# A graph-attention layer stack on one core: one chunk of rows in 64 fetched by SyncE, and the weights of the self messages in PSUM

## What was changed

Three things.

1. Of the groups 18, 34, 50, ... 402 (a period of AHEAD = 16 groups, at place AT = 2 in it) the last chunk of the four is no longer gathered by GpSimd. SyncE's program, now called send and run in the GCN stage too, does it. bring loads the 128 row numbers of that chunk from src in HBM into one partition of SBUF (ahead_idx, two buffers). fetch loads eight of them a turn into registers and issues eight DMAs of one row each, from the table into one partition of ahead (two buffers); over 16 turns that makes 128. push waits for all 128 and for the buffer in the ring, and copies ahead into the chunk of rows with one DMA, counted by the semaphore pushed. Who needs the rows of such a group waits for pushed as well.
2. The loops that pace writes hold AHEAD = 16 turns in place of 4 on GpSimd, ScalarE, TensorE and VectorE, and 32 on SyncE. Group numbers and the values waited for are worked out accordingly (landed gives the value of rows_in at which a group's gathers are in).
3. The 4 weights of each self message are first copied to a new PSUM buffer, own (a copy of 128 x 392), and the multiplication in place reads them from there.

The diff, without the lines in which only RING * i became AHEAD * i and the arguments passed through:

```diff
+AHEAD, AT = 16, 2
+BURST = P // AHEAD
...
+    B.update(ahead=T.sb("ahead", [P, 2, width]), ahead_idx=T.sb("ahead_idx", [1, 2, P], I32))
...
+    pushed, ahead_free = M.sem(L + "pushed"), M.sem(L + "ahead_free")
+
+    def landed(i, c):
+
+        turn, rest = CH * AHEAD // RING, CH * (c // RING + 1)
+        if c % RING == AT % RING and not (isinstance(i, int) and AHEAD * i + c < AHEAD + AT):
+            turn, rest = turn - 1, rest - (c // AHEAD + (c % AHEAD >= AT) - 1)
+        return 16 * turn * i + 16 * rest
+
+    def ahead(i, c):
+
+        return c % AHEAD == AT and not (isinstance(i, int) and AHEAD * i + c < AHEAD)
+
+    idx_in = [M.sem(f"{L}ahead_idx_in{b}") for b in range(2)]
+    ahead_in = [M.sem(f"{L}ahead_in{b}") for b in range(2)]
 
     def gather(pool):
         def group(i, c):
-            g = RING * i + c
+            j, g = c % RING, AHEAD * i + c
             pool.wait_ge(idx_staged, g + 1)
             wait(pool, rows_used, g - 3)
             pool.sem_inc(begun, 1)
-            for k in range(CH):
-                pool.indirect_dma_start(B["rows"][:, c, k, :], None, table,
-                                        bass.IndirectOffsetOnAxis(ap=B["idx"][:, c, k:k + 1], axis=0)
-                                        ).then_inc(rows_in[c], 16)
-        pace(pool, NG, [(group, 0)], RING)
-
-    def send_mods(sp):
-        def group(i, c):
-            g = RING * i + c
+            for k in range(CH - ahead(i, c)):
+                pool.indirect_dma_start(B["rows"][:, j, k, :], None, table,
+                                        bass.IndirectOffsetOnAxis(ap=B["idx"][:, j, k:k + 1], axis=0)
+                                        ).then_inc(rows_in[j], 16)
+        pace(pool, NG, [(group, 0)], AHEAD)
+
+    def send(sp):
+        regs = [sp.alloc_register(f"{L}sp_row{r}") for r in range(BURST)]
+        own = AT % RING
+        count = (NG - 1 - AT) // AHEAD
+
+        def known(n):
+
+            return not isinstance(n, int) or n < count
+
+        def mods(i, c):
+            j, g = c % RING, 2 * AHEAD * i + c
             wait(sp, hot_built, g - 3)
-            sp.dma_start(B["mod"][:, c, :], mod_rows[one(g), :].to_broadcast([P, GE])).then_inc(mod_in[c], 16)
-        pace(sp, NG, [(group, 0)], RING)
+            sp.dma_start(B["mod"][:, j, :], mod_rows[one(g), :].to_broadcast([P, GE])
+                         ).then_inc(mod_in[j], 16)
+
+        def bring(i, c):
+
+            n, b = 2 * i + c // AHEAD, c // AHEAD % 2
+            if c % AHEAD == 0 and known(n):
+                at = (AHEAD * n + AHEAD + AT) * GE + (CH - 1) * P
+                sp.dma_start(B["ahead_idx"][0:1, b, :], src[bass.ds(at, P)].rearrange("(a e) -> a e", a=1)
+                             ).then_inc(idx_in[b], 16)
+
+        def fetch(i, c):
+
+            n, b, part = 2 * i + c // AHEAD, c // AHEAD % 2, c % AHEAD
+            if not known(n):
+                return
+            if part == 0:
+                wait(sp, pushed, 16 * (n - 1))
+                sp.sem_inc(ahead_free, 1)
+                sp.wait_ge(idx_in[b], 16 * (i + c // AHEAD // 2 + 1))
+                sp.sem_inc(ahead_free, 1)
+            sp.load(regs, B["ahead_idx"][0:1, b, part * BURST:(part + 1) * BURST])
+            for r in range(BURST):
+                p = part * BURST + r
+                row = sp.snap(regs[r], min_val=0, max_val=S.N - 1)
+                sp.dma_start(B["ahead"][p:p + 1, b, :], table[bass.ds(row, 1), :]).then_inc(ahead_in[b], 16)
+
+        def push(i, c):
+
+            n, b = 2 * i + c // AHEAD, c // AHEAD % 2
+            if c % AHEAD == AT - 1 and known(n):
+                sp.wait_ge(ahead_in[b], 16 * P * (i + c // AHEAD // 2 + 1))
+                sp.sem_inc(ahead_free, 1)
+                wait(sp, rows_used, AHEAD * n + (AHEAD + AT - 3))
+                sp.dma_start(B["rows"][:, own, CH - 1, :], B["ahead"][:, b, :]).then_inc(pushed, 16)
+        pace(sp, NG, ([(mods, 0)] if gat else []) + [(bring, AHEAD), (fetch, 0), (push, -AHEAD)], 2 * AHEAD)
...
-            wait(act, rows_in[j], 64 * (i + c // RING))
+            j, g = c % RING, AHEAD * i + c
+            used = c - RING
+            wait(act, rows_in[j], landed(i, used))
+            if ahead(i, used):
+                wait(act, pushed, 16 * (i + used // AHEAD))
...
-                pe.wait_ge(rows_in[j], 64 * (i + c // RING + 1))
+                pe.wait_ge(rows_in[j], landed(i, c))
+                if ahead(i, c):
+                    pe.wait_ge(pushed, 16 * (i + c // AHEAD))
...
-            dve.wait_ge(rows_in[j], 64 * (i + c // RING + 1))
+            dve.wait_ge(rows_in[j], landed(i, c))
+            if ahead(i, c):
+                dve.wait_ge(pushed, 16 * (i + c // AHEAD))
...
+            own = T.ps("ps_own")[:, 0:S.NW * HEADS].rearrange("p (w h) -> p w h", h=HEADS)
...
+                    dve.tensor_copy(own, K["feat"][:, 0:S.NW, FEAT:ROW]).then_inc(begun, 1)
+                    dve.wait_ge(begun, 2)
                     body = K["feat"][:, 0:S.NW, 0:FEAT].rearrange("p w (h f) -> p w h f", h=HEADS)
-                    dve.tensor_tensor(body, body, K["feat"][:, 0:S.NW, FEAT:ROW].unsqueeze(3).to_broadcast(
-                        [P, S.NW, HEADS, HID]), ALU.mult).then_inc(begun, 1)
-                    dve.wait_ge(begun, 2)
+                    dve.tensor_tensor(body, body, own.unsqueeze(3).to_broadcast([P, S.NW, HEADS, HID]),
+                                      ALU.mult).then_inc(begun, 1)
+                    dve.wait_ge(begun, 3)
                 either(dve, fast["dve"], slow["dve"])
 
-            if gat:
-                @block.sync
-                def _(sp):
-                    either(sp, fast["send_mods"], None)
+            @block.sync
+            def _(sp):
+                either(sp, fast["send"], None)
```

More of the change, by code:

```diff
@@ L684, in weights, with fast_edges @@
     return B["weight"][b][:, 0:CH * HEADS].rearrange("p (c h) -> p c h", c=CH)
-def fast_edges(L, M, K, S, B, table, mod_rows, width, gat):
+def fast_edges(L, M, K, S, B, src, table, mod_rows, width, gat):
     NG = S.NG
@@ L722, in stage @@
         def stage(i, c):
-            j, g = c % RING, RING * i + c
-            wait(act, rows_in[j], 64 * (i + c // RING))
+            j, g = c % RING, AHEAD * i + c
[3 more added lines that the diff above has]
+                wait(act, pushed, 16 * (i + used // AHEAD))
             act.copy(B["idx"][:, j, :], at1(K["src_t"], g)).then_inc(idx_staged, 1)
@@ L738, in weigh @@
         def weigh(i, c):
-            g = RING * i + c
+            g = AHEAD * i + c
             act.wait_ge(logit_step, 4 * g + 4)
@@ L743, in weigh @@
             act.activation(B["msg"][:, c % 2, :, FEAT:ROW], B["logit"][:, c % 2, :, :], ACT.Exp).then_inc(weighed, 1)
-        pace(act, NG, [(weigh, 2), (stage, RING + 2)] if gat else [(stage, RING)], RING)
+        pace(act, NG, [(weigh, 2), (stage, RING + 2)] if gat else [(stage, RING)], AHEAD)
     def pe_program(pe):
         def look(i, c):
-            j, g, b = c % RING, RING * i + c, c % 2
+            j, g, b = c % RING, AHEAD * i + c, c % 2
             pe.wait_ge(hot_built, g + 1)
@@ L773, in total @@
             mm.then_inc(summed, 1)
-        pace(pe, NG, [(total, 1), (look, 3)] if gat else [(total, 0)], RING)
+        pace(pe, NG, [(total, 1), (look, 3)] if gat else [(total, 0)], AHEAD)
     def dve_program(dve):
@@ L780, in add @@
         def add(i, c):
-            g, b = RING * i + c, c % 2
+            g, b = AHEAD * i + c, c % 2
             if c % RING == 0:
@@ L799, in hots @@
                 wait(dve, near_made, g - 3)
-                dve.wait_ge(mod_in[j], 16 * (i + c // RING + 1))
+                dve.wait_ge(mod_in[j], 16 * (AHEAD // RING * i + c // RING + 1))
                 dve.tensor_scalar(B["hot_t"][:, j, :], B["mod"][:, j, :], K["part"][:, 0:1], None, ALU.is_equal)
@@ L826, in dve_program @@
         steps = [(messages, 1), (add, -1), (logits, 2), (hots, 3)] if gat else [(add, 0), (hots, 3)]
-        pace(dve, NG, steps, RING)
-    return dict(gather=gather, send_mods=send_mods, act=act_program, pe=pe_program, dve=dve_program)
+        pace(dve, NG, steps, AHEAD)
+    return dict(gather=gather, send=send, act=act_program, pe=pe_program, dve=dve_program)
 def general_buffers(T, gat):
@@ L969, in any_edges, with build_edges @@
     return dict(gather=gather, act=act_program, pe=pe_program, dve=dve_program)
-def build_edges(nc, L, M, K, S, table, mod_rows, width, gat, flag):
+def build_edges(nc, L, M, K, S, src, table, mod_rows, width, gat, flag):
     with ExitStack() as scope:
@@ L979, in build_edges @@
             B["weight"] = [G["ps_rel"], G["ps_as"]]
-        fast = fast_edges(L, M, K, S, B, table, mod_rows, width, gat)
+            own = T.ps("ps_own")[:, 0:S.NW * HEADS].rearrange("p (w h) -> p w h", h=HEADS)
+        fast = fast_edges(L, M, K, S, B, src, table, mod_rows, width, gat)
         slow = any_edges(L, M, K, S, B, G, table, width, gat)
@@ L1538, in build_gnn @@
```

(4 more changed lines are left out.)

## What the kernel has to compute

```python
# GCN (64 columns)
norm = dinv[src] * dinv[dst]
out = segment_sum(h[src] * norm[:, None], dst, n)
# GAT (4 heads of 64 columns)
e = alpha_s[src] + alpha_d[dst]
e = where(e > 0, e, NEG_SLOPE * e)
w = exp(e - emax[dst])
att = w / segment_sum(w, dst, n)[dst]
out = segment_sum(att[:, :, None] * h[src], dst, n)
```

## Baseline

| | us |
|---|---|
| median of 3 runs | 8609.02 |
| lowest, highest | 8606.26, 8611.03 |
| the profiled execution | 8589.99 |
| its span | 8588.2 |
| GpSimd busy in the span | 5478.2 |
| VectorE busy | 4903.7 |
| TensorE busy (matmul) | 4918.6 |
| ScalarE busy | 1670.4 |

### One profiled run, no edit

How to read it: one execution, slowest core, us unless ns; L and a number is a source line. 1 busy time by engine, 2 the same in 40 slices (tenths; PEclk the granted TensorE clock), 3 DMA queues, 4 the chain that set the end, 5 groups by cost and what they waited for, 6 DMA issues and landing times. The chain is left out here.

```text
span 8588.2 us, 116637 instructions
## 1 busy us (share of the span) xinstructions
PE 4918.6 (57%) x24735; PEld 3874.5 (45%) x24736; DVE 4903.7 (57%) x12102; ACT 1670.4 (19%) x7079; POOL 5478.2 (64%) x5451
## 2 busy tenths in 40 slices
PE   3433333333365666666666756666666652469994
PEld 2333333333343444444444534444444442449994
DVE  7722222222236777777777877777777777853335
ACT  3400000000021111111111611111111112353331
POOL 0177777777736777777777077777777767605552
PEclk9999999999986777777777777777787776559997
DMA  5411111111124555555555245555555540212226
GB/s 187 156 26 26 26 26 26 26 26 26 26 58 110 133 132 133 133 133 133 133 132 131 65 117 132 133 133 133 133 133 132 133 111 28 93 53 70 70 70 211
DMA packets 489094, 834.64 MB, mean 97 GB/s; under 512 B 120075, under 2 KB 333320, under 8 KB 482374
## 3 DMA queue, kind: packets, MB, share of 16 engines
q0 software_dynamic: 232576, 551.37, 25.4%
q1 hardware_dynamic: 243156, 269.74, 10.7%
q10 hardware_dynamic: 13298, 12.80, 0.4%
HBM read 751.38 MB, written 82.11 MB: 97 GB/s over the span
## 5 line engine op out<-in xcount | busy, mean ns | idle before, releaser
L707 POOL DMA_INDIRECT gat_rows<-gat_table,gat_idx x3328 | 3202.1, 962 | 1040.6 <-issue 900.9
L771 PE MATMUL gat_ps_sum<-gat_msg,gat_hot 128*128 128x260 f32 x6656 | 2401.7, 523 | 1097.0 <-DVE feat L790 1092.5
L771 PEld LDWEIGHTS gat_ps_sum<-gat_msg,gat_hot 128*128 128x128 f32 x6656 | 1645.5, 259 | 1471.9 <-DVE gat_msg L824 1114.5
L707 POOL DMA_INDIRECT gcn_rows<-gcn_table,gcn_idx x1664 | 1570.7, 944 | 857.7 <-issue 505.1
L771 PE MATMUL gcn_ps_sum<-gcn_rows,gcn_hot 128*128 128x64 f32 x3328 | 809.4, 425 | 1295.0 <-issue 945.8
L771 PEld LDWEIGHTS gcn_ps_sum<-gcn_rows,gcn_hot 128*128 128x128 f32 x3328 | 740.9, 328 | 1363.6 <-issue 1363.6
L790 DVE SCALAR_TENSOR_TENSOR feat<-gcn_ps_sum,in_first,feat 128x64 f32 x416 | 118.1, 284 | 1637.9 <-PE gcn_ps_sum L771 1637.9
L814 DVE TENSOR_TENSOR gat_logit<-gat_rows,gat_near 128x16 f32<-128x16 f32 x832 | 147.8, 178 | 1129.6 <-DMA gat_rows<-gat_table,gat_idx 1121.4
L756 PEld LDWEIGHTS gat_ps_near<-gat_tab,gat_hot_t 128*128 128x128 bf16 x6656 | 267.5, 102 | 897.6 <-issue 738.7
L756 PE MATMUL gat_ps_near<-gat_tab,gat_hot_t 128*128 128x24 bf16 x6656 | 312.6, 178 | 540.1 <-DVE gat_hot L802 536.2
L802 DVE TENSOR_TENSOR gat_hot<-gat_count,mod_t 128x512 f32<-128x512 f32 x832 | 566.4, 681 | 0.0
(11 more groups left out here) (319 smaller groups left out, 6975.8 us busy)
## 6 DMA issues: line engine op xcount, KB each, us to landing
gat_mod<-mod_rows SPq DMA_DIRECT2D x832, 128.0 KB
gi_mods<-mod_rows SPq DMA_DIRECT2D x52, 1024.0 KB, 4.6
gat_rows<-gat_table,gat_idx POOLq DMA_INDIRECT x3328
gcn_rows<-gcn_table,gcn_idx POOLq DMA_INDIRECT x1664, 2.4
gat_table<-feat SPq DMA_DIRECT2D x28, 910.0 KB, 4.2
mix_rows<-y_rows SPq DMA_DIRECT2D x98, 256.0 KB, 5.1
xn_rows<-ffi_z SPq DMA_DIRECT2D x7, 1792.0 KB, 6.7
out_dram<-feat ACTq DMA_DIRECT2D x48, 256.0 KB
```

The source lines that it names most:

```text
L707: pool.indirect_dma_start(B["rows"][:, c, k, :], None, table, bass.IndirectOffsetOnAxis(ap=B["idx"][:, c, k:k + 1], axis=0)).then_inc(rows ...
L771: mm = pe.matmul(B["ps_sum"][b][:, 0:width], B["hot"][:, j, k, :], rhs, start=(k == 0), stop=(k == CH - 1))
```

## Timing with the edit

Faster: a run takes 1.4% less time than it did.

The changed kernel takes **8485.99 us** (median of 4 executions, 8483.22 to 8491.02) against 8609.17 us for the kernel before on the same chip: a ratio of 0.9858 (95% interval 0.9841 to 0.9875), 123 us less. Measured once more in a later session (called a1), beside the kernels of the experiments, it was 0.9866 (0.985 to 0.9883), 8478.18 against 8593.86, 116 us less; that the parts add had let me expect 110 to 116 there, and that they help one another over 120. The forecast was 8488, inside 8470 to 8650.

A forecast was written before the change was run, and what follows sets the result against it. GpSimd's gather issue rate was taken to bound the three edge stages. 93.8 us from moved gathers, nothing for SyncE and 28.0 from PSUM weights made 121.8 off 8589.99: forecast 8468 profiled, 8488 as median, range 8470 to 8650.

The forecast's parts named there:

- The bound: GpSimd's gather issue rate, one each about 1.25 us, sets the time of all three edge stages, about 6600 us.
- Part 1: 25 gathers fewer on GpSimd per edge stage: 31.3 us saved in each gat stage, 31.2 in gcn, 93.8 together.
- Part 2: SyncE's fetching work per 16 groups: 75.2 us against GpSimd's 78.9, so 3.7 us to spare and no cost.
- I am wrong if VectorE waits for the mod rows: Stated sign of failure on VectorE: its wait for mod rows (on L801) was forecast as nothing.
- rival B: SyncE slightly over its period in gat stages, a row of 0.484 to 0.51 us; 0.50 gives 8558; chance 0.11.
- Rival C: SyncE outright the bound through one-row DMAs in gat stages, from 0.51 us a row; 8763 at 333 ns; chance 0.20.
- The wait in push: SyncE's wait for messages three groups back costs nothing; mod rows queued behind it are wanted about 10 us later.
- The rule on instruction fetch: Longer loops may refetch code at the branch back, about 2.3 us; inside the slack on SyncE and VectorE.
- rival D: GpSimd pays an instruction fetch for its longer loop: 172 us more, 8660; chance 0.04.
- Part 3: Gat stage starts, own weights in PSUM: first gathers run at once, seventeenth 14.0 us earlier, 28.0 us over two stages.
- Rival E: At the gat stage starts the gathers still wait for the self-message multiplication: 8516; chance 0.05.
- 20 us a stage if nothing but their number counted: Upper side given for the gain at each gat stage start, if only the number of gathers counted.

## Review

### Why the prediction was right, step by step

**The bound.** Right. GpSimd's beat did not change, and the gathers taken from it, 50 in the gat stages and 25 in the gcn stage, make most of the gain; the starts of the gat stages make the rest. The clearest case is the gcn stage: 31.2 us forecast, 31.3 in the trace and 30.0 alone.

**Part 1.** In each gat stage the forecast of 31.3 us was some 3 too high: of a1's 41.6 the start takes 13.2 (below), which leaves 28.4. Of the missing, 1.9 is SyncE, by the kernel with half the loads; about one microsecond I can't place.

**Part 2.** The conclusion, that SyncE costs next to nothing, was right; the sum behind it was wrong, and that so little came of it was luck. By the forecast's own sign ("I am wrong if VectorE waits for the mod rows") this part failed. The rows cost less than I had, and all the rest more. The rows and their spacing, in the first trace of after:

```profile
L767 SPq DMA_DIRECT2D gat_ahead<-gat_table x6400: 224/228/298, 2592.8 to 6862.8; - x194
L763 SPq TENSOR_LOAD <-gat_ahead_idx x800: 684/717/946, 2591.9 to 6858.9; - x160
L742 SPq DMA_DIRECT2D gat_mod<-mod_rows x832: 327/359/592, 2590.9 to 6923.8; - x167
```

```profile
3381.99 3.53 SPq L767 DMA_DIRECT2D gat_ahead<-gat_table  x8
3388.82 0.37 SPq L742 DMA_DIRECT2D gat_mod<-mod_rows  x1
3389.52 0.25 SPq L750 DMA_DIRECT2D gat_ahead_idx<-in_src_dram  x1
3391.04 3.61 SPq L767 DMA_DIRECT2D gat_ahead<-gat_table  x8
3394.92 0.36 SPq L742 DMA_DIRECT2D gat_mod<-mod_rows  x1
3396.21 3.21 SPq L767 DMA_DIRECT2D gat_ahead<-gat_table  x8
3399.67 0.50 SPq L776 DMA_DIRECT2D gat_rows<-gat_ahead  x1
```

Eight rows in 3.20 us, the last 0.23 of it: one each 0.425 us, not 0.454, 54.4 us a period in place of 58.1. The mod row and the load of eight registers take 1.28 us of a 4.68 us turn, 20.5 us a period in place of 15.7; the load alone is 0.72 where I had 0.38, from loads of one and four registers. To 74.9 us comes what I had only as a rule against it: rows end at 3385.52 and the next turn's mod row is issued at 3388.82, 3.3 us for 0.2 elsewhere, at SyncE's loop end once in 32 groups, so 1.55 us a period. Some turns have eight rows in 3.53 us and not 3.20, because one row of theirs starts 0.32 us late: 66 times between 3000 and 4500 us, 1.1 us a period. Index load and push with their waits are about 2 us. 79.75 less 74.9 leaves 4.9 for all of these, where the sum had 1.4. So there was no 3.7 us to spare but 0.85 too much, and what kept that off the time was the slack, which I had put at 20 us a stage in rival B and which the line above puts at 16. **Rival B's mechanism is what happened**, though not by its cause, a dearer row, and at its lowest price: (0.85 x 25 - 20) x 2 = 2.5 us by its formula, 3.7 in a1 and nothing in the first trace. Rival C decides where it said: sixteen rows more make SyncE the bound and the kernel slower than before.

The wait in push cost nothing, as forecast: SyncE waits there 13.1 us in the first gat stage, 10.4 of them before 3000 us, and no wait of VectorE names the push.

**The rule on instruction fetch.** The queues that fetch instructions moved 539 packets where the earlier trace rows has 64. VectorE waited 3.0 us, 22 times, once in 16 groups, and SyncE 3.3 us once in 32 groups; the nearest row had given 2.3. The rule of the Trainium skill, "Runtime: NRT & Kernel Launch", Instruction fetch mechanics, agrees in direction, with those numbers. GpSimd showed nothing (its longest "issue" gap is 0.3 us, above; a1 has a few of up to 2.8, but only late in the gat stages, where SyncE is behind, and the kernel with half the loads has none), and the kernel with longer loops alone has a ratio of 1.0: rival D is out. That SyncE's gaps are code being fetched was not isolated by a run, but the first trace of after speaks for it. SyncE's loop comes to its end ten times in each of the three edge stages. After each of the nine branches back it stands still for 2.4 to 3.1 us, and an 8 KB instruction packet starts 0.9 to 1.5 us after the branch, 27 times of 27; after the tenth branch, which leaves the loop, there is no gap. The late rows inside the turns have such a packet too, within 1.5 us of each.

**Part 3.** 28.0 us were forecast, 25.6 measured alone. From first to seventeenth gather the stage start takes 31.4 us, before 44.6: 13.2 gained and not 14.0 (13.5 in the second gat stage). The copy took 0.57 us (0.56 forecast), the multiplication 26.29 and not 0.1 more; the miss is at its end: the messages end at 2622.10 and the waiting gather starts at 2622.90, 0.8 us later, where I had 0.2. Rival E is out, and the kernel with the copy in SBUF shows why. The "20 us a stage if nothing but their number counted" was a slip that the sum did not use: 2663.88 less 2639.3 is 24.6.

**The size.** By its own stages the forecast of 121.8 was 7 us too high; the medians differ by 116 and 123. That 8488 came within 2 us of 8485.99 is in part luck: executions of one kernel differ by more than that with the time of their gathers, and 123 is the larger of the two differences.

### What to carry to other kernels

Where an engine's issue rate is the bound, give some of its issues to engines that have issue time left, and budget that time a period at a time with the register loads, the loop ends and the waits in it: here the rows themselves were two thirds of SyncE's period, and the third that I had misjudged decided whether it kept up. Read an engine's idle time by stretch before calling it spare; a total over a stage can lie wholly at its ends. Where a long two-input instruction on VectorE runs beside gathers on GpSimd, try it with one input in PSUM.

### What the runs showed of the hardware

- A two-input VectorE instruction of 26.29 us holds up an indirect gather on GpSimd until it ends when both inputs lie in SBUF (26.21 us), and not when one lies in PSUM (0.97 us). SyncE's DMAs are not held beside it: in the kernel with rows only, eight were issued in 3.24 us, 2.7 us after such an instruction had begun.
- SyncE issues one-row DMAs with addresses in registers every 0.425 us, ScalarE every (3.12 - 0.22) / 7 = 0.41; a load of eight registers takes 0.72 us in the gat stages, of sixteen 1.16.
- With a loop of 16 groups VectorE lost some 3 us once in 16 groups in one gat stage and nothing in the other, whose steps are the same. With one of 32 groups SyncE lost some 3 us at each branch back, with an instruction packet each time.
- Gathers take 944 and 946 ns at the median in one execution of a program and 947 and 949 in another; the kernel with the copy in SBUF had 945 and 947. The cause is open.
